# Two mixture-of-experts loops: item values read ahead, four banks instead of two, down products four items behind

## What was changed

All item values of a mixture are loaded to registers ahead of its loop on TensorE, VectorE and ScalarE (TensorE and VectorE now load one value for both block and expert and mask it apart). The up products go round four banks (2 to 5) in place of two, `h_in` and `h_cols` have four buffers each, and the down product of item n-4 comes in step n. Blocks are turned three for two items only at the start, then nine for eight. The semaphores of the gather ring are shared by the mixtures; the ring stays at 8. The masks are built one step earlier.

```diff
+UPS, HBUF, BEHIND = 4, 4, 4
 def turned_by(n):
-    return min(NB, 1 + 3 * n // 2)
+    return min(NB, 1 + 3 * n // 2, 4 + 9 * n // 8)
...
-        def item_load(engine, which, r, what, n, NI, most):
-
-            k = min(LOADS, NI - n)
-            return engine_values(which, items[r][0:1, what, n:n + k], most)
+        def item_values(which, r, what, NI, most):
+
+            v = []
+            for n in range(0, NI, LOADS):
+                v += engine_values(which, items[r][0:1, what, n:min(n + LOADS, NI)], most)
+            return v
...
+                es = item_values(mybir.EngineType.Activation, r, EXPERT, NI, E - 1)
                 for n in range(NI + 1):
                     if n < NI:
-                        if n % LOADS == 0:
-                            es = item_load(act, mybir.EngineType.Activation, r, EXPERT, n, NI, E - 1)
-                        e = es[n % LOADS]
+                        e = es[n]
...
-                dve.tensor_scalar(items[r][:, BLOCK, 0:NI], item[0:1, 1, 0:NI], float(NB - 1), 128.0, ALU.min, ALU.mult)\
+                step(dve.tensor_scalar(item[0:1, 2, 0:NI], item[0:1, 1, 0:NI], float(NB - 1), 128.0, ALU.min, ALU.mult))
+                dve.tensor_tensor(items[r][:, BLOCK, 0:NI], item[0:1, 2, 0:NI], item[0:1, 0, 0:NI], ALU.add)\
...
-                e, at = {}, {}
-                for n in range(NI + 3):
+                place = item_values(mybir.EngineType.PE, r, BLOCK, NI, (NB - 1) * C + E - 1)
+                for n in range(NI + BEHIND):
                     if 0 <= n - 1 < NI:
                         j = n - 1
-                        if j % LOADS == 0:
-                            for i, v in enumerate(item_load(pe, mybir.EngineType.PE, r, BLOCK, j, NI, (NB - 1) * 128)):
-                                at[j + i] = v
                         pe.wait_ge(m.w, j + 1)
                         pe.wait_ge(m.x_copied, min(j + 1, NB))
-                        if j >= 2:
-                            pe.wait_ge(m.h_in, j - 1)
+                        if j >= UPS:
+                            pe.wait_ge(m.h_in, j - UPS + 1)
                         for i in range(UP // 128):
-                            mm = pe.matmul(bank[2 + j % 2][:, i * 128:(i + 1) * 128],
+                            mm = pe.matmul(bank[2 + j % UPS][:, i * 128:(i + 1) * 128],
                                            w_block[:, j % 3, i * 128:(i + 1) * 128],
-                                           x_cols[:, bass.ds(at[j], 128)],
+                                           x_cols[:, bass.ds(place[j] & ((NB - 1) * C), 128)],
                                            start=True, stop=True)
                         mm.then_inc(m.up, 1)
-                        at.pop(j)
                     for k in range(turned_by(n - 1) if n else 0, turned_by(n)):
-                        pe.wait_ge(m.gathered[k % RING], 16 * (k // RING) + 16)
+                        pe.wait_ge(gathered[k % RING], 16 * ((r * NB + k) // RING) + 16)
                         if k >= 2:
                             pe.wait_ge(m.x_copied, k - 1)
                         pe.transpose(bank[k % 2][:, 0:128], x_rows[:, k % RING, :], ident[:, :]).then_inc(m.turned, 1)
-                    if n >= 3:
-                        j = n - 3
-                        if j % LOADS == 0:
-                            for i, v in enumerate(item_load(pe, mybir.EngineType.PE, r, EXPERT, j, NI, E - 1)):
-                                e[j + i] = v
-                        ej = e.pop(j)
+                    if n >= BEHIND:
+                        j = n - BEHIND
+                        ej = place[j] & (E - 1)
                         pe.wait_ge((m.act, m.h_in)[r], j + 1)
                         if j >= 2:
                             pe.wait_ge(m.y, j - 1)
                         for i in range(K):
-                            mm = pe.matmul(bank[6 + j % 2][:, 0:C], h_cols[:, j % 2, i * 128:(i + 1) * 128],
+                            mm = pe.matmul(bank[6 + j % 2][:, 0:C], h_cols[:, j % HBUF, i * 128:(i + 1) * 128],
                                            w_down[:, bass.ds(ej * (K * C) + i * C, C)],
                                            start=(i == 0), stop=(i == K - 1))
```

More of the change, by code:

```diff
@@ L233, in metaformer @@
         w_block = sb("w_block", [128, 3, F0], F32, moe_ctx)
-        h_in = sb("h_in", [128, 2, F0], F32, moe_ctx)
-        h_cols = sb("h_cols", [128, 2, F0], F32, moe_ctx)
+        h_in = sb("h_in", [128, HBUF, F0], F32, moe_ctx)
+        h_cols = sb("h_cols", [128, HBUF, F0], F32, moe_ctx)
         w_up1 = sb("w_up1", [128, E1 * 2 * F1], F32, moe_ctx)
@@ L279, in metaformer @@
         y_weighed, y_added, y_turned, x_moe = sem("y_weighed"), sem("y_added"), sem("y_turned"), sem("x_moe")
+        gathered = [sem(f"gathered{i}") for i in range(RING)]
         class Moe:
             def __init__(m, n):
-                m.gathered = [sem(f"m{n}_gathered{i}") for i in range(RING)]
                 m.scattered = sem(f"m{n}_scattered")
@@ L536, in moe_pool @@
                         in_offset=bass.IndirectOffsetOnAxis(ap=token[r][:, j:j + 1], axis=0))\
-                        .then_inc(m.gathered[j % RING], 16)
+                        .then_inc(gathered[j % RING], 16)
                 pool.wait_ge(rt_table, 4 * r + 2)
@@ L729, in moe_act @@
                             act.wait_ge(m.h_in, j + 1)
-                            if j >= 2:
-                                act.wait_ge(m.down, j - 1)
-                            act.activation(h_cols[:, j % 2, :], h_in[:, j % 2, :], ACT.Gelu_apprx_tanh)\
+                            if j >= HBUF:
+                                act.wait_ge(m.down, j - HBUF + 1)
+                            act.activation(h_cols[:, j % HBUF, :], h_in[:, j % HBUF, :], ACT.Gelu_apprx_tanh)\
                                 .then_inc(m.act, 1)
@@ L735, in moe_act @@
                             act.wait_ge(m.up, j + 1)
-                            if j >= 2:
-                                act.wait_ge(m.h_in, j - 1)
-                            act.activation(h_in[:, j % 2, 0:F1], bank[2 + j % 2][:, 0:F1], ACT.Silu)\
+                            if j >= HBUF:
+                                act.wait_ge(m.h_in, j - HBUF + 1)
+                            act.activation(h_in[:, j % HBUF, 0:F1], bank[2 + j % UPS][:, 0:F1], ACT.Silu)\
                                 .then_inc(m.act, 1)
@@ L1038, in moe_vector @@
                 dve.wait_ge(moe_w[r], 16 * (3, 3 * W1_LOADS)[r])
-                e, at = {}, {}
                 dve.wait_ge(rt_table, 4 * (r + 1))
+                place = item_values(mybir.EngineType.DVE, r, BLOCK, NI, (NB - 1) * C + E - 1)
                 dve.wait_ge(acc_zero, r + 1)
-                for n in range(NI + 3):
-                    if n == 2:
+                for n in range(NI + BEHIND):
+                    if n == 1:
                         item_masks(r, E)
@@ L1046, in moe_vector @@
                         pair_weights(r)
-                    if n < NI:
-                        j = n
-                        if j % LOADS == 0:
-                            for i, v in enumerate(item_load(dve, mybir.EngineType.DVE, r, EXPERT, j, NI, E - 1)):
-                                e[j + i] = v
                     if 0 <= n - 1 < NI:
@@ L1055, in moe_vector @@
                             dve.wait_ge(m.up, j + 1)
[L1056 to L1060, removed]
+                            if j >= HBUF:
+                                dve.wait_ge(m.act, j - HBUF + 1)
+                            dve.tensor_tensor(h_in[:, j % HBUF, :].rearrange("p (k s) -> p k s", k=M0),
+                                              bank[2 + j % UPS][:, :].rearrange("p (k s) -> p k s", k=M0),
+                                              wT[:, W_SM, bass.ds((place[j] & (E - 1)) * M0 + B1ROW, M0)].unsqueeze(2)
                                               .broadcast_to([128, M0, 128]), ALU.add).then_inc(m.h_in, 1)
@@ L1063, in moe_vector @@
                             dve.wait_ge(m.act, j + 1)
[L1064 to L1067, removed]
-                    if n >= 3:
-                        j = n - 3
-                        if j % LOADS == 0:
-                            for i, v in enumerate(item_load(dve, mybir.EngineType.DVE, r, BLOCK, j, NI, (NB - 1) * C)):
-                                at[j + i] = v
-                        ej = e.pop(j)
+                            if j >= HBUF:
+                                dve.wait_ge(m.down, j - HBUF + 1)
+                            dve.tensor_tensor(h_cols[:, j % HBUF, 0:F1], h_in[:, j % HBUF, 0:F1],
+                                              bank[2 + j % UPS][:, F1:2 * F1], ALU.mult).then_inc(m.h_in, 1)
+                    if n >= BEHIND:
+                        j = n - BEHIND
+                        ej = place[j] & (E - 1)
                         mask = item[:, 4, j:j + 1]
-                        acc = y_acc[:, bass.ds(at.pop(j), C)]
```

(1 more changed line is left out.)

## What the kernel has to compute

```python
# first mixture, 8 experts                       # second mixture, 16 experts
hdn = gelu(flat @ w1[e] + b1[e])                 # hid = silu(x @ wg) * (x @ wu)
out = out + combine[:, e:e+1] * (hdn @ w2[e] + b2[e])   # out = acc + ce[:, None] * (hid @ wd)
```

## Where the time went without the edit

| | |
|---|---|
| three runs | 425.56 us median (424.02 to 426.84) |
| profiled execution | 430.32 us, its span 428.5 us |
| TensorE matmul busy | 356.8 us (83%) |
| VectorE, ScalarE, GpSimd busy | 235.6, 214.1, 195.5 us |
| granted TensorE clock, mean | 0.91 |
| up products (line 1452) / down products (line 1473) | 95.1 / 72.3 us |
| turns of gathered blocks (line 1462) | 16.5 us, idle before them 9.8 us, of it 9.7 us for the gathers |

### One profiled run, no edit

One profiled execution on the slowest core, in us unless ns is written; L12 is line 12 of the kernel. 1 busy time (PEld: TensorE's weight loads), 2 busy tenths in 40 slices (PEclk: granted clock), 3 DMA queues, 4 the chain that ended last, 5 costly groups with the idle time before them and its releaser, 6 DMA issues.

```text
span 428.5 us, 7850 instructions
## 1 busy us (share of the span) xinstructions
PE 356.8 (83%) x2497; PEld 303.6 (71%) x2497; DVE 235.6 (55%) x547; ACT 214.1 (50%) x549; POOL 195.5 (46%) x209
## 2 busy tenths in 40 slices
PE   6999999999777564899999749989826999899904
PEld 3667999999654343899999726577604898799902
DVE  2759756561234744466777628377485543355415
ACT  4366133333243754476766335656453576566513
POOL 9519995350000337577775500000203777677720
PEclk9899999999959869799999959999986799999965
DMA  5014444542383236594111170000012212111146
GB/s 154 6 24 84 102 104 75 69 66 27 49 291 102 70 97 196 154 306 127 51 57 38 38 202 2 2 0 0 2 55 61 58 51 55 45 52 51 51 129 189
DMA packets 44014, 35.26 MB, mean 82 GB/s; under 512 B 3800, under 2 KB 39752, under 8 KB 43976
## 3 DMA queue, kind: packets, MB, share of 16 engines
q1 hardware_dynamic: 36412, 24.70, 22.1%
q0 software_dynamic: 4096, 8.40, 6.7%
q10 hardware_dynamic: 3468, 1.67, 2.4%
HBM read 21.12 MB, written 7.34 MB: 66 GB/s over the span
## 4 chain that ended last, share of the span: by engine, by line
PE 69%; DVE 9%; DMA 9%; issue 4%; POOL 4%; ACT 3%; ACTq 1%; SPq 0%; POOLq 0%; DVEq 0%
PE bank L1452 16%; PE bank L1363 11%; PE bank L1473 11%; DMA x_rows<-tok,token 4%; POOL x_rows L534 3%; PE bank L1313 3%; PE bank L1214 2%; DMA ln_sq<-y 2%; PE bank L1397 2%; PE bank L1298 2%; PE bank L1499 2%; PE bank L1540 2%; PE bank L1232 2%; PE bank L1462 1%; PE bank L1220 1%
## 5 line engine op out<-in xcount | busy, mean ns | idle before, releaser
L1452 PE MATMUL bank<-x_cols,w_block 128*128 x688 | 95.1, 283 | 3.2 <-ACT x_cols L724 2.4
L1452 PEld LDWEIGHTS bank<-x_cols,w_block 128*128 128x128 f32 x688 | 86.4, 197 | 5.6 <-issue 5.4
L534 POOL DMA_INDIRECT x_rows<-tok,token x64 | 60.9, 952 | 51.2 <-DVE dest L1004 28.7
L541 POOL DMA_INDIRECT y<-wide,dest x64 | 62.1, 971 | 29.4 <-DVE wide L1086 18.4
L1473 PE MATMUL bank<-w_down,h_cols 128*128 x500 | 72.3, 282 | 1.7 <-DVE wide L1086 1.6
L1473 PEld LDWEIGHTS bank<-w_down,h_cols 128*128 128x128 f32 x500 | 64.3, 196 | 3.1 <-issue 2.5
L1363 PE MATMUL bank<-cmap,cw 128*128 128x112 f32 (+2 forms) x480 | 57.5, 275 | 0.0
L1363 PEld LDWEIGHTS bank<-cmap,cw 128*128 128x128 f32 x480 | 55.8, 192 | 1.5 <-issue 1.4
L528 POOL MEMSET wide<- 128x4096 f32 x2 | 7.0, 3512 | 105.3 <-DVE xs L1137 60.9
L721 ACT ACTIVATE w_block<-w_up 128x512 f32 x86 | 53.5, 622 | 1.0 <-issue 0.5
L324 POOL TENSOR_TENSOR cw<-pw_in,dw_band 128x640 f32<-128x640 f32 x24 | 39.3, 1663 | 28.5 <-PE bank L1363 15.0
(11 more groups left out here) (213 smaller groups left out, 580.3 us busy)
## 6 DMA issues: line engine op xcount, KB each, us to landing
cmap<-heads SPq DMA_DIRECT2D x48, 64.0 KB
w_up<-in_L_ffn_w_dram SPq DMA_DIRECT2D x1, 2048.0 KB, 8.6
tok<-ln_sq SPq DMA_DIRECT2D x8, 256.0 KB, 2.4
w_up<-in_L_ffn_gate_w_dram SPq DMA_DIRECT2D x4, 512.0 KB
w_up<-in_L_ffn_up_w_dram SPq DMA_DIRECT2D x4, 512.0 KB
w_down<-in_L_ffn_down_w_dram SPq DMA_DIRECT2D x4, 512.0 KB
wide<-y SPq DMA_DIRECT2D x8, 256.0 KB, 4.5
ln_sq<-y SPq DMA_DIRECT2D x8, 256.0 KB, 5.0
```

The lines of the kernel that those rows point to most:

```text
L534: pool.indirect_dma_start(out=x_rows[:, j % RING, :], out_offset=None, in_=tok_dram[r], in_offset=bass.IndirectOffsetOnAxis(ap=token[r][:, ...
L541: pool.indirect_dma_start(out=y_dram[r], in_=y_acc[:, s * C:(s + 1) * C], in_offset=None, out_offset=bass.IndirectOffsetOnAxis(ap=dest[r][ ...
L1452: mm = pe.matmul(bank[2 + j % 2][:, i * 128:(i + 1) * 128], w_block[:, j % 3, i * 128:(i + 1) * 128], x_cols[:, bass.ds(at[j], 128)], star ...
```

## A guess before measuring

TensorE was taken to set the pace in both mixtures. From 425.5 us, minus 4 for the turning, minus 1 for the first mixture's wait and plus 2.5 for the register loads gave 423 us, range 416 to 431.

## Timing with the edit

The kernel now needs 1.1% more time.

The changed kernel took 431.63 us, median of 29 runs (426.2 to 434.08); the kernel before, in the same comparison, 428.51 us (422.99 to 434.2). The ratio is 1.0107 with a 95% interval of 1.0076 to 1.0138: slower by 1.1%. It is taken from undisturbed runs alone, so it is not the quotient of the two medians. The profiled execution of the kernel before (430.32 us) lay above its median.

The account below looks back on a forecast made before the run.

Parts of the forecast that it names:

- TensorE sets the pace and the change removes no matmul: Both mixtures: TensorE is busy for all of a full 10 us stretch, 92 matmuls; only its idle time can be won.
- four banks and four buffers: Up products and h buffers: they take away waits that a full TensorE does not have, so 0.
- Three blocks for two items starve the second mixture; nine for eight wins 4 us: Second mixture: gathers need 1.89 us an item against about 1.5; nine for eight needs 1.42, minus 4 us.
- The 5 us wait for a gather in the first mixture mostly returns: First mixture: most of the 4.97 us wait returns, block order and ring being unchanged; a later start hides inside: minus 1 us.
- The register loads cost 0.3 us a group, 2.5 us net: Ahead of the first turns, 10 and 12 groups: plus 3 us in the second mixture, part under a wait, plus 2.5 net.
- the sum: Whole kernel: 425.5 - 4 - 1 + 2.5 = 423 us.
- the opposite case: Strongest way to slower: 0.88 us a group, second mixture some 9 us later, clock falls in both gaps: 432 us; slower 0.26.

## Review

### Why the prediction was wrong

The main cause of the slower time is that the register loads ahead of the loops leave TensorE idle for 3.1 to 5.2 us at the start of the two mixtures, and its granted clock, 1.0 in a running mixture, then stands at 0.50 for the first two or three up products: 2.07 us each in place of 1.06 to 1.15 us. The kernel before had such products in three of the six starts profiled; with the loads ahead and nothing between them it was all eight, and with TensorE kept busy none of six. With a matmul of ones put between the loads, and the loads left ahead, the kernel took 425.8 to 425.9 us, 0.9965 and 0.9984 of the kernel before, where the changed kernel has 1.0107. With the loads put back into the loops, and the rest of the change kept, it took 426.64 us, 0.9942 of the kernel before.

- *TensorE sets the pace and the change removes no matmul.* Right: a full stretch of 10 us has 92 matmuls before and after. That four banks and four buffers by themselves give nothing was not tested. A second bound was not seen: in the second mixture GpSimd's 64 DMA issues need 79.6 us by themselves, and with the loads in the loops the mixture takes just that.
- *Three blocks for two items starve the second mixture; nine for eight wins 4 us.* Right in size; that the order of turning did it is not shown by itself. From 350 to 370 us TensorE went from 133 to 184 matmuls, and with the loads back in the loops the second mixture took 79.6 us against 83.5 to 85.1 us before, 3.9 to 5.4 us less; that kernel has the four banks and the later down products too. With the loads ahead as the only change, and three blocks for two items, the same 20 us held 180 matmuls: a late start alone takes most of the starvation away. In the changed kernel the second mixture took 82.6 and 83.6 us: the late and slow start cost 2.9 to 4.0 us against the loads in the loops.
- *The 5 us wait for a gather in the first mixture mostly returns; the later start hides in it: minus 1 us.* The wait is gone while the loads give the gathers time to run ahead; it came back, 3.2 us, once the loads were back in the loops. But the first mixture took 87.3 to 87.4 us against 86.2 to 89.6 us in three profiles before, so no gain can be told. The wait that was read from one profile was the largest of three (5.0, 3.8 and 1.2 us).
- *The register loads cost 0.3 us a group, 2.5 us net.* This is the step that failed. A load itself takes 0.33 us on TensorE, but one follows another every 0.43 to 0.46 us, so the first turns came 4.6 and 5.1 us after VectorE had written the table of items and, counted from the first gather, 2.6 and 4.2 us later than before. More than that, the sum had no term for the clock; it stood only in the sentence on the opposite case, as something that needed 0.88 us a group. It needed no such price. Measured by the ratios, the loads ahead cost 1.0107 - 0.9942 = 1.65%, about 7 us, where the sum had 2.5 us; keeping TensorE busy gave back 1.2 to 1.4%, which leaves 0.2 to 0.4% for the delay and is within the intervals of nothing. In the old loop, with two banks and three blocks for two items, the loads ahead cost only 0.2% (-0.5 to 0.8%), although both starts were slow: their price depends on the rest of the kernel.
- *The opposite case, 432 us by a second mixture that starts 9 us later and a fall of the clock.* The fall of the clock came, with half of the price per group that it assumed and a second mixture 4.2 us later. That 431.63 us is so near to 432 is partly luck: the kernel before stood at 428.51 us in that comparison and not at 425.5 us, so the change cost 1.1% where the opposite case had 1.5%.

The Trainium skill, in the page "TensorE: Matmul & The Clock Gate", Part 1: The HAM clock gate, says that an idle TensorE is given half of its 2.4 GHz clock, and that one kernel shows, at its start, different numbers of slow matmuls from run to run. The traces show both at the starts of the mixtures: eight matmuls took 2.07 us after the gaps and 1.06 us later, and the half speed at the start of the second mixture lasted about 8 us from the first turn in one profile of the changed kernel and about 10 us in the other.

What stays open: the ratios put 5 to 6 us on the idle TensorE, while inside the mixtures the profiles show 2.4 us less for the second and 0.8 us less for the first with TensorE kept busy. The rest would lie in stretches with the same program. Between the mixtures the profiles took 83.1 and 84.4 us in the changed kernel, 81.2 to 83.1 us before and 81.3 and 84.3 us with TensorE kept busy, and the clock fell there in some executions and not in others. No run held that stretch fixed. Nor do the times tell the two starts apart, though the lengths of the mixtures do: with TensorE kept busy in the first mixture alone the kernel took 429.95 us, in the second alone 429.75 us.

### What to carry to other kernels

Work that is moved ahead of a loop on the sequencer of TensorE can be paid twice, as here: by its own length and by the clock at which the loop then starts. Two remedies worked in this kernel: a matmul that nothing reads between such instructions (0.9965 and 0.9984 in place of 1.0107), or leaving them in the loop (0.9942). A wait that is read from one profile should be taken as one draw: here it was 5.0, 3.8 and 1.2 us in three. Before a starved engine is fed faster, add up the issue time of the engine that feeds it: here, 79.6 us of GpSimd's issues were the next bound.

### What the hardware showed

- A load of four values to registers takes 0.31 us on ScalarE, 0.33 us on TensorE and 0.34 us on VectorE, and successive ones come 0.43 to 0.46 us apart on TensorE. In the loop of the kernel with the loads put back they cost TensorE nothing that can be seen: 93 and 91 matmuls in the stretches 350 to 360 and 360 to 370 us.
- GpSimd issues one indirect DMA every 1.25 us (gathers) to 1.28 us (scatters) when nothing holds it up; 64 of them took 79.6 us in the second mixture with the loads in the loops, with no interval above 1.3 us.
- After 3.1 to 5.2 us in which TensorE only loaded registers, its granted clock stood at 0.50 in all eight starts profiled, and the first eight matmuls took 2.07 us; with four to six matmuls of ones among the loads they took 1.15 us in all six.
- The same program does not take the same time in each execution: the stretch ahead of the first mixture took 154.2 to 158.5 us and the one between the mixtures 81.2 to 84.6 us over eleven profiles.
